# A mixture-of-experts stage with one step less between its two products, a smaller ring of hidden tiles, and the last three weight splits of a job moved from the next job's start to its own end

**Profile.** The page is one execution under the profiler, slowest core; times in us unless marked ns, Lnnn a source line. Parts: engine busy times, 40 slices in busy tenths (PEclk is TensorE's granted clock), DMA queues, the critical chain, the costliest instruction groups (busy, mean ns, idle before and its releaser), DMA issues.

```text
span 1764.2 us, 27021 instructions
## 1 busy us (share of the span) xinstructions
PE 1677.1 (95%) x10906; PEld 1410.4 (80%) x10906; DVE 880.1 (50%) x1592; ACT 697.0 (40%) x1314; POOL 306.3 (17%) x257
## 2 busy tenths in 40 slices
PE   7999999999999999999999978994999999999996
PEld 6888888888888888888888766773888888888985
DVE  4334443444444434444344566774768447548841
ACT  5333333333333333333333334443556345336631
POOL 3200211011101111011100341555211011001101
PEclk9999999999999999999999989995899999999998
DMA  6601820111101110111002630114656437427611
GB/s 223 221 5 52 134 68 20 39 55 55 50 8 52 55 52 7 52 55 52 7 7 91 221 112 28 57 41 140 233 140 209 138 94 230 145 88 237 219 34 21
DMA packets 54067, 165.10 MB, mean 94 GB/s; under 512 B 10581, under 2 KB 10965, under 8 KB 53377
## 3 DMA queue, kind: packets, MB, share of 16 engines
q1 hardware_dynamic: 38032, 131.88, 21.7%
q0 software_dynamic: 15888, 31.19, 8.5%
HBM read 143.54 MB, written 55.64 MB: 113 GB/s over the span
## 4 chain that ended last, share of the span: by engine, by line
PE 87%; ACT 3%; DVE 3%; DMA 3%; issue 2%; POOL 1%; another core or an unknown queue 0%; SPq 0%; ACTq 0%; POOLq 0%; DVEq 0%
PE psum L404 64%; PE psum L745 13%; PE psum L409 5%; PE psum L524 4%; ACT P L1331 2%; DMA out_x<-xg,meta 1%; PE psum L606 1%; DMA ya<-residuals 1%; POOL out_x L1567 0%; PE psum L678 0%; DMA xg<-expert_rows 0%; DMA raw<-in_Wv 0%; DMA xs<-in_x 0%; DVE mx L982 0%
## 5 line engine op out<-in xcount | busy, mean ns | idle before, releaser
L404 PE MATMUL psum<-ctx,Wk 128*128 128x512 f32 x1536 | 384.9, 399 | 0.0
L404 PE MATMUL psum<-Wv,ctx 128*128 128x512 f32 x1536 | 368.7, 389 | 0.0
L404 PEld LDWEIGHTS psum<-Wv,ctx 128*128 128x128 f32 x1536 | 288.3, 188 | 59.9
L404 PEld LDWEIGHTS psum<-ctx,Wk 128*128 128x128 f32 x1536 | 279.2, 188 | 55.6
L881 DVE SCALAR_TENSOR_TENSOR kT<-psum,bkc,kT 128x512 fp32r<-128x512 f32 x128 | 96.0, 750 | 387.7 <-ACT kT L1245 387.7
L404 PE MATMUL psum<-xgT,Wh 128*128 128x256 f32 (+2 forms) x1536 | 268.8, 327 | 4.9 <-issue 4.8
L404 PEld LDWEIGHTS psum<-xgT,Wh 128*128 128x128 f32 x1536 | 239.2, 191 | 26.4 <-issue 7.2
L745 PE MATMUL psum<-Wh,hs 128*128 128x512 f32 x1056 | 258.8, 391 | 0.0
L745 PEld LDWEIGHTS psum<-Wh,hs 128*128 128x128 f32 x1056 | 194.6, 188 | 36.9
L1245 ACT ACTIVATE kT<-psum,bkc 128x512 fp32r<-128x512 f32 x128 | 88.3, 690 | 248.3 <-PE psum L404 248.2
L1410 ACT ACTIVATE gl<-psum,b1c 128x512 f32<-128x512 f32 x128 | 88.0, 688 | 225.6 <-PE psum L404 225.6
(11 more groups left out here) (146 smaller groups left out, 1780.7 us busy)
## 6 DMA issues: line engine op xcount, KB each, us to landing
raw<-in_W SPq DMA_DIRECT2D x128, 512.0 KB, 4.2
expert_rows<-in_spare_rows SPq DMA_DIRECT2D x16, 1042.0 KB, 8.0
raw<-in_ctxT SPq DMA_DIRECT2D x32, 512.0 KB
xg<-expert_rows POOLq DMA_DIRECT2D x32, 256.0 KB, 5.5
low_parts<-Olo POOLq DMA_DIRECT2D x32, 128.0 KB, 2.4
oT<-low_parts SPq DMA_DIRECT2D x8, 512.0 KB, 4.9
out_x<-x SPq DMA_DIRECT2D x12, 256.0 KB
xs<-in_x SPq DMA_DIRECT2D x4, 512.0 KB, 7.2
```

The costliest lines, as they stand in the source:

```text
L404: mm = pe.matmul(dst, l, r, start=n == 0, stop=n == len(pairs) - 1)
```

**Starting point.**

| what | value |
|---|---|
| median of 3 runs | 1767.6 us (1766.07 to 1768.43) |
| the profiled execution's own time, and its span | 1766.07 us, 1764.2 us |
| mean granted TensorE clock | 0.977 of full speed |
| busy over the span: PE, DVE, ACT, POOL | 95%, 50%, 40%, 17% |
| expert stage, first `up` matmul to last `down` matmul issued | 1238.4 to 1746.8 us |
| width of jobs 0 to 7, by the matmuls of their steps in the chain | 384, 256, 512, 256, 512, 256, 256, 384 |
| one `up` in the chain at width 256, 384, 512 | 1.43, 2.10, 2.72 us |
| VectorE cast of `gl` to the high part of `hs`, x128 | 0.430 us mean |

**Computes.**

```python
logits = xf @ Wr + br
topv, _ = lax.top_k(logits, 2)
masked = jnp.where(logits >= topv[:, 1:2], logits, -jnp.inf)
weights = jax.nn.softmax(masked, axis=-1)
h = jax.nn.gelu(jnp.einsum('td,edh->eth', xf, W1) + b1[:, None, :], approximate=False)
expert_out = jnp.einsum('eth,ehd->etd', h, W2) + b2[:, None, :]
out = jnp.einsum('etd,te->td', expert_out, weights)
```

**Change tried.**

- The hidden tiles: before, a ring of four slots, where `gl[r]` shares its 2 KB with the low part of `hs[r]`. After, two separate `gl` and three separate `hs`.
- The Gelu of step n waits, before, for `down` of step n-4; after, for VectorE's split of step n-2. VectorE's split of step n waits, after, also for `down` of step n-3.
- `LAG`, the steps between `up` and `down`, goes from 3 to 2.
- The next job's weight tiles 0 to 11 were split in steps 4 to 15 and tiles 12 to 15 in steps 0 to 3 of the next job. After, tiles 0 to 12 are split in steps 3 to 15; ScalarE splits tiles 13, 14 and 15 after the weighted bias, before the next job's first Gelu; VectorE splits tile 13 before `weighted` and tiles 14 and 15 behind it, before the next job's first hidden tile.

```diff
--- before.py
+++ after.py
@@ -159,9 +159,8 @@
         slots.append((s0 + 44, c0 + 44))
         Wh = [[place(f"Wh{n}{i}", kb[i], [P, 1024], F32R) for i in range(2)] for n, kb in enumerate(slots)]
         e0 = o + 80
-        HS = 4
-        gl = [place(f"gl{r}", e0 + 4 * r, [P, WIDE]) for r in range(HS)]
-        hs = [[place(f"hs{r}{i}", e0 + 4 * r + (2, 0)[i], [P, WIDE], F32R) for i in range(2)] for r in range(HS)]
+        gl = [place(f"gl{r}", e0 + 2 * r, [P, WIDE]) for r in range(2)]
+        hs = [[place(f"hs{r}{i}", e0 + 4 + 4 * r + 2 * i, [P, WIDE], F32R) for i in range(2)] for r in range(3)]
 
         def sem(name):
             return stack.enter_context(nc.semaphore(name))
@@ -243,7 +242,7 @@
         out_wide = [sem(f"out_wide{q}") for q in range(2 * E)]
 
 
-        LAG = 3
+        LAG = 2
 
         def turned_at(i):
             return {7: 0, 9: 1, 11: 2, 13: 3}.get(i)
@@ -736,7 +735,7 @@
 
             def down(q, i, width):
                 n = NI * q + i
-                hr = hs[n % HS]
+                hr = hs[n % 3]
                 pe.wait_ge(h_lo, n + 1)
                 if i == 0 and q:
                     pe.wait_ge(y_done, CH * q)
@@ -1124,23 +1123,25 @@
 
             def job(q, more):
 
-                for i in range(NI):
+                for i in range(NI + LAG + 1):
                     n = NI * q + i
-                    hi, lo = (x[:] for x in hs[n % HS])
-                    v.wait_ge(gelu_done, n + 1)
-                    v.tensor_copy(hi, gl[n % HS][:]).then_inc(h_hi, 1)
-                    v.wait_ge(h_hi, n + 1)
-                    v.tensor_tensor(lo, gl[n % HS][:], hi, ALU.subtract).then_inc(h_lo, 1)
+                    if i < NI:
+                        hi, lo = (x[:] for x in hs[n % 3])
+                        v.wait_ge(gelu_done, n + 1)
+                        if n >= 3:
+                            v.wait_ge(y_psum, n - 2)
+                        v.tensor_copy(hi, gl[n % 2][:]).then_inc(h_hi, 1)
+                        v.wait_ge(h_hi, n + 1)
+                        v.tensor_tensor(lo, gl[n % 2][:], hi, ALU.subtract).then_inc(h_lo, 1)
                     if q == 0 and i < 3:
                         split_low(0, 10 + 2 * i)
                         split_low(0, 11 + 2 * i)
-                    if i > LAG and more:
+                    if i == NI + 1:
+                        weighted(q)
+                    if more and i >= LAG + 1:
                         split_low(q + 1, i - LAG - 1)
-                    if i <= LAG and q % E:
-                        split_low(q, NI + i - LAG - 1)
                     if more and turned_at(i) is not None:
                         rows_low(q + 1, turned_at(i))
-                weighted(q)
 
             split_low(0, 3)
             v.wait_ge(count_done, 2)
@@ -1384,8 +1385,9 @@
                 s.activation(xgT[q % 2][0][:, :, c * P:(c + 1) * P], src, ACT.Copy).then_inc(xgT_hi, 1)
 
             def split_next(q, i):
-                s.wait_ge(y_psum, NI * (q - 1) + i + 1)
-                split_high(w_load(q, i), Wh[i][0][:])
+                if i >= 0:
+                    s.wait_ge(y_psum, NI * (q - 1) + i + 1)
+                    split_high(w_load(q, i), Wh[i][0][:])
 
             def weighted_bias(q, more):
 
@@ -1405,19 +1407,21 @@
                     s.wait_ge(h_psum, n + 1)
                     if n == 0:
                         s.wait_ge(rows_sent[(NT - 2) % 3], sent(NT - 2))
-                    if n >= HS:
-                        s.wait_ge(y_psum, n - HS + 1)
-                    s.activation(gl[n % HS][:], bank[n % 3], ACT.Gelu, bias=b1c[:, col:col + 1]).then_inc(gelu_done, 1)
+                    if n >= 2:
+                        s.wait_ge(h_lo, n - 1)
+                    s.activation(gl[n % 2][:], bank[n % 3], ACT.Gelu, bias=b1c[:, col:col + 1]).then_inc(gelu_done, 1)
                     if q == 0 and i < 3:
                         split_first(10 + 2 * i)
                         split_first(11 + 2 * i)
-                    if i > LAG and more:
+                    if more:
                         split_next(q + 1, i - LAG - 1)
-                    if i <= LAG and q % E:
-                        split_next(q, NI + i - LAG - 1)
-                    if more and turned_at(i) is not None:
-                        rows_high(q + 1, turned_at(i))
+                        if turned_at(i) is not None:
+                            rows_high(q + 1, turned_at(i))
                 weighted_bias(q, more)
+                if more:
+                    split_next(q + 1, NI - 3)
+                    split_next(q + 1, NI - 2)
+                    split_next(q + 1, NI - 1)
 
             split_first(4)
             s.wait_ge(count_done, 2)
```

**Effect.** Run time went up by 0.57%.

The kernel after takes 1777.96 us (median of 7 runs, 1774.47 to 1786.69), the kernel before 1768.2 us beside it (7 runs, 1765.57 to 1772.08). The ratio is 1.0057 with a 95% interval of 1.0043 to 1.0073: slower by 0.57%, some 10 us. Over 28 runs the kernel after has a median of 1777.93 us.

The account below looks back on a forecast made before the run. The prediction took TensorE to bound the expert stage. Waits of 11.5 us at the turns plus 1 us in job 0, less 1.5 us hidden, gave about +11 us: 1778 us, range 1770 to 1785.

Parts of the forecast that it names:

- TensorE bounds the stage: Expert stage: TensorE waits only 6.3 us in 530, and the change neither adds nor removes a matmul.
- nothing is lost inside a job: Inside a job, LAG 2 leaves two `up` and two `down`, 5.6 us at width 256, for Gelu and split.
- in job 0, where 1 us was predicted: Job 0: the fourth hidden tile, late behind weight loads, is wanted one `up` earlier, costing 1 us more.
- splits ahead of the first hidden tile: Turns between jobs: two weight splits (2 x 1.22 us) precede VectorE's first hidden tile; TensorE stands 11.5 us over all turns.
- its count of three `down` done at 4.1 us and three `up` at 8.6: Turn 5 to 6, from the last `up`: TensorE's work ends at 8.6 us, hidden tile comes at 12.7; about 4 us idle.
- The hidden-tile term: Turns and job 0: TensorE waits 11.5 us for first hidden tiles at turns, plus 1 us in job 0.
- the branch term: Turns between jobs: no such term was forecast; the count gave no idle time between last `down` and first `up`.
- the 1.5 us wait for gathered rows: TensorE's existing wait for gathered rows: probably hides as much of the new waiting, 1.5 us.

**Why the prediction was right in its total and not in all its parts.**

**The cause.** The change makes the kernel 10 us slower (1768.2 to 1777.96 us) through TensorE standing idle where one expert's job gives way to the next: 6.4 us more of waiting for hidden tiles (the split results of Gelu, `hs`), which now come behind weight splits, and 5.5 us more of idle time ahead of the next job's first `up`, which TensorE's branch to that job causes and the shorter lag lays bare. The two halves were separated on the chip. The lag of 2 in place of 3, alone, gave +0.28%. Putting the three weight splits back into the next job's first steps, with the lag and the small rings kept, brought the kernel after from +0.57% down to +0.31%. With the old lag and ring kept, moving the splits made TensorE wait 3.5 us for hidden tiles where the kernel after waits 6.4, and gave +0.09%, which is not told apart from no change. The small rings made no difference that shows by themselves: these two kernels, one with the old ring and one with the new, stand at 1.0028 and 1.0031, with intervals of some 0.15% to either side. The new rings with the moved splits were not run apart; at the turn between two 256-row jobs the trace shows that the Gelu was done 2.7 us before VectorE came to it.

**Right: TensorE bounds the stage, and nothing is lost inside a job.** The prediction held that with a lag of 2 the two `up` and two `down` in between cover Gelu and split. The waits for hidden tiles in the kernel after are at turns, but for 0.40 us in job 0, where 1 us was predicted.

**Right in mechanism, too large in size: splits ahead of the first hidden tile.** The prediction counted along VectorE's program order that at the turn between two 256-row jobs the first hidden tile comes 12.7 us after the last `up`; the trace has 12.5 us (1637.07 to 1649.53). TensorE stood 3.7 us there in all, predicted 4. But summed over the turns, 11.5 us of waiting for hidden tiles were forecast (its terms turn by turn add up to 11.2), and 6.0 us came (6.4 with job 0). Ahead of the first `down`, TensorE waited 1.89 us at the turn from job 0 to 1 (predicted 2), 1.18 us each from 2 to 3 and 4 to 5 (1.3) and 1.75 us from 5 to 6 (4). From 6 to 7 (2) and into the two 512-row jobs (0.3 each) no wait for a hidden tile appears; idle time ahead of `up`, the next point, had already given VectorE the time it needed.

**Missed: the branch.** The step that failed is a term put at nothing: the prediction let the first `up` of a job follow the last `down` of the job before without a gap, as in its count of three `down` done at 4.1 us and three `up` at 8.6. The runs show 7.5 us of idle time there, 5.5 us more than in the kernel before. Each job ends in a branch that picks the next job's width. In every kernel with that branch the first `up` behind a narrow (256-row) job starts 3.8 to 4.4 us after VectorE's last hidden tile of the job, whatever is left to do in between:

| kernel | last hidden tile done, first `up`, job 5 to 6 | apart | of it idle |
|---|---|---|---|
| before | 1628.56, 1632.41 | 3.85 us | 0.29 us |
| after | 1639.14, 1643.28 | 4.14 us | 1.95 us |
| after with the three splits put back | 1630.59, 1634.94 | 4.35 us | 2.15 us |
| the same without TensorE's branches | 1625.02, 1627.05 | 2.03 us | none |

With a lag of 3 a 256-row job ends in four `down` (5.6 us) and they fill nearly all of that time; with 2 it ends in three (4.3 us). So the idle time ahead of `up` at the four turns behind a narrow job rose from 2.05 us (0.37, 0.60, 0.29, 0.79) to 7.54 us (2.17, 1.74, 1.95, 1.68). That the branch is what holds it was shown by writing the same jobs in a straight line on TensorE: with the three splits put back in both, the idle time at these turns went from 7.4 us to nothing. The kernel went from 1771.5 to 1760.7 us, 0.26% less than the kernel before. Not all of that comes from the turns: in the two profiles 4.5 us of the difference arose ahead of the expert stage. Which event in the last steps lets TensorE's queue go on to the branch was not isolated; the end of the last `up` (5.9 to 6.4 us before the next one) fits the numbers as well as the last hidden tile.

The Trainium skill, "Runtime: NRT & Kernel Launch", section "Instruction fetch mechanics", says that a taken branch whose target is outside the two pages held forces a fetch by DMA before execution can go on. The trace agrees: with the branches the profile has one 16 KB packet on an instruction queue in each of the four turns behind a narrow job, starting at the turn from job 5 to 6 some 2.6 us before the first `up`; without the branches it has none there. What the 2.6 us are made of, besides the 1 us or so of the packet, no run here shows. The Trainium skill, "Advanced Engine Details and Errata", section "Control Flow Timing", gives a compare-and-branch about 108 ns. An estimate from it is 0.2 us for the two that lead to a 512-row job. The 1.7 to 2.2 us of idle time that went with the branches at each turn are far above that, and here the measurement decides.

**Why the total held.** The hidden-tile term was too large by 6.1 us (12.5 forecast with job 0, 6.4 measured), the branch term of 5.5 us was not forecast at all, and the 1.5 us wait for gathered rows went away as forecast; what was measured adds up to 6.4 + 5.5 - 1.5 = 10.4 us, where 11 were forecast. Part of this is one thing under two names: the idle time ahead of `up` gives VectorE that much time to catch up, so at the turn between two narrow jobs 1.95 us of branch and 1.75 us of hidden tile come near the 4 us that were forecast. Into a 512-row job, however, the branch's time is a pure loss that the splits do not have. The profiled stage, from the first `up` to the first scatter of the last job, grew from 509.0 to 521.8 us. Of the 2.4 us that this leaves beyond 10.4, about 1.6 us are matmuls at half the clock behind one of the turns. (The profiled executions are further apart than the medians; 2.9 us more arose ahead of the stage.) Two errors of nearly one size and opposite sign gave a good number. That was luck: the size of the total is no evidence for the parts.

**What to carry to other kernels.**

At the seam between two runs of a pipelined loop, count each engine's program order from the last product of the old run to the first of the new one; a small operation put into that stretch costs time on an engine that is half idle on average. Count also what a branch on the busiest engine needs: here it was free only while queued work covered it, so a pipeline made one step shorter can lay it bare. The branch shows as idle time without a releaser, which is easily passed over when it is small.

**What the runs showed of the hardware that was not expected.**

With a branch to the next job's code, 3.8 to 4.4 us passed from the last hidden tile of a 256-row job to TensorE's first `up` of the next one, whether four or three `down` were left to do. Without the branch it was 2.03 us at the turn from job 5 to 6, all of it matmuls. In each of the five kernels with the branches, at each of the four turns behind a 256-row job, a 16 KB packet on an instruction queue started 2.3 to 3.0 us before that `up`; the kernel without them had none there.

After such a turn TensorE was granted half its clock for some 3 us, in some turns. In the kernel after, at the turn from job 5 to 6, with 3.7 us of idle time within some 8 us, the windows of time show it (the figure behind POOL's is the granted clock, 1.00 being 2.4 GHz and 0.50 being 1.2 GHz):

```profile
1646.00:1649.00 3.00, 1.83 (x16) 1.63 (x14) 2.96 (x5) 0.69 (x1) 2.70 (x2) 1.00 0.76 130
...
1650.00:1651.00 1.00, 1.00 (x4) 0.76 (x3) 0.98 (x2) 0.31 (x1) 0.24 (x1) 0.50 1.01 336
1651.00:1652.00 1.00, 1.00 (x4) 0.81 (x3) 0.74 (x2) 0.00 (x0) 0.00 (x0) 0.50 0.99 221
1652.00:1653.00 1.00, 1.00 (x5) 0.90 (x5) 0.00 (x0) 0.00 (x0) 0.00 (x0) 0.50 0.86 233
1653.00:1654.00 1.00, 1.00 (x10) 1.00 (x9) 0.00 (x0) 0.00 (x0) 0.00 (x0) 0.91 0.77 166
```

The first `down` took 2.79 us, where it took 1.65 to 1.67 us behind the same wait at three other turns, and the `up` behind it 1.84 in place of 1.43: about 1.6 us more. With the kernel before and a lag of 2 alone, the same dip came at two turns (1 to 2 and 5 to 6) with only 1.9 us of idle time each: the three `up` of the turn from job 1 to 2 took 10.05 us and the three of that from 3 to 4, equally wide, 8.41 us:

```profile
1359.55 10.05 PE L404 MATMUL psum<-xgT,Wh 128*128 128x512 f32 x36 [1.94 <-issue]
...
1500.26 8.41 PE L404 MATMUL psum<-xgT,Wh 128*128 128x512 f32 x36 [1.70 <-issue]
```

Idle pieces of 1.7 to 2.2 us thus cost about 1.6 us more at some turns and nothing at others; what decides it is left open.
